# Attributes of the last layer kept in SBUF, sums cleared by fours, first records of the plain passes loaded a stage ahead

## What was changed

`k.conv` becomes a list of 25 SBUF pieces of four windows each, laid over buffers that are spent by the last pass (the source side's attribute sums, the sort's row numbers, the window numbers of the source side, the relation layer's inverses, the upper part of `acc`), and a new tensor for the rest. ScalarE copies the weighted attributes from PSUM to these pieces; their stores and fetches, the buffers `kept` and `conv`, and the waits on them are gone. The last stage has four output buffers in place of two. The ring of one-hot tiles in `sum_pass` has five places in place of six. The memset of `acc` in `gine_end` is done by fours, each after its windows were turned. The first four blocks of records of each plain pass are loaded by the SyncE queue in the block of the stage in front, into buffers that are made ahead of it.

```diff
...
         k.raw_src = dram("raw_src", [P, ET, CS])
-        k.conv = dram("conv_rows", [P, W, F])
         k.table_qv = dram("table_qv", [NP, 2 * F])
...
         k.totals = k.banks[:, 0:2, :].rearrange("p b n -> p (b n)")[:, 0:(W + 1) * R].rearrange("p (w r) -> p w r", r=R)
-        k.win = {"dst": k.sb("win_dst", [1, NT], I32), "src": k.sb("win_src", [1, NT], I32)}
+        k.win_src = k.sb("win_src", [P, NT], I32)
+        k.win = {"dst": k.sb("win_dst", [1, NT], I32), "src": k.win_src[0:1, :]}
         k.row_src = k.sb("row_src", [P, ET], I32)
...
         k.s_par, k.s_bias, k.s_etr, k.s_et, k.s_ec, k.s_spent = (k.sem(f"s_{n}") for n in ("par", "bias", "etr", "et", "ec", "spent"))
-        k.s_parked = [k.sem(f"s_parked{i}") for i in range(2)]
         k.s_agg, k.s_aggt = k.sem("s_agg"), k.sem("s_aggt")
...
         attention_to_relation(k)
+        k.recs = {}
         k.more = {s: k.sb(f"more_{s}", [P, W + 1, MORE[s]]) for s in SIDES}
...
         relation_pass(k, "src")
-        gine_tables(k)
-        sum_pass(k, "src")
+        with ExitStack() as second:
+            k.recs["src"] = second.enter_context(nc.sbuf_tensor("recs_src", [P, NREC, BT, CS], F32))
+            gine_tables(k)
+            sum_pass(k, "src")
+        k.recs["dst"] = k.sb("recs_dst", [P, NREC, BT, CD])
         gine_end(k)
+        wide4 = lambda flat: [flat[:, i:i + G4 * F].rearrange("p (n f) -> p n f", f=F) for i in range(0, flat.shape[1] - G4 * F + 1, G4 * F)]
+        spent = [k.more["src"][:, :, :].rearrange("p w n -> p (w n)"), k.row_src[:, :].bitcast(F32), k.win_src[:, :].bitcast(F32),
+                 k.inverse[:, :, :].rearrange("p w r -> p (w r)"), k.inverse3[:, :, :, :].rearrange("p w i r -> p (w i r)").bitcast(F32),
+                 k.acc_flat[:, (W + 1) * F:]]
+        old = [four for flat in spent for four in wide4(flat)]
+        rest = k.sb("conv", [P, W - G4 * len(old), F])
+        k.conv = old + [rest[:, w:min(w + G4, rest.shape[1]), :] for w in range(0, rest.shape[1], G4)]
         sum_pass(k, "dst")
...
+def load_ahead(k, e, s):
+    for c in range(NREC):
+        e.dma_start(k.recs[s][:, c, :, :], k.rec[s][:, c * BT:(c + 1) * BT, :]).then_inc(k.s_rec[c], 16)
 class Stream:
...
         def sync(e):
+            load_ahead(k, e, "src")
             for c in range(chunks):
...
         lone, ids = {n: sb(f"lone_{n}", [P, 2, F]) for n in ("sync", "scalar")}, {n: sb(f"ids_{n}", [1, 2, P], I32) for n in ("sync", "scalar")}
-        st = Stream(k, side, sb("recs", [P, NREC, BT, COLS[side]]), sb("far", [P, RING, GT, F]), lone, ids)
-        HOT = 6
+        st = Stream(k, side, k.recs[side], sb("far", [P, RING, GT, F]), lone, ids)
+        HOT = 5
         hot = sb("hot", [P, HOT, GT, P])
...
         et = sb("et", [n_more, 2, G4 * P])
-        kept = None if gine else sb("kept", [P, 2, G4 * P])
...
                     e.wait_ge(k.s_product, p0 + (c - NREC + 1) * RG)
-                st.load(e, c)
+                    st.load(e, c)
                 if c:
                     single_rows(c - 1)
-                if not gine and c >= 7 and (c - 7) % 4 == 0:
-                    j = (c - 7) // 4
-                    w0, n = WIN4[j]
-                    e.wait_ge(k.s_spent, f0 + j + 1)
-                    e.dma_start(k.conv[:, w0:w0 + n, :], kept[:, j % 2, 0:n * P]).then_inc(k.s_parked[j % 2], 16)
             single_rows(BLOCKS - 1)
-            if not gine:
-                for b in range(2):
-                    e.wait_ge(k.s_parked[b], 16 * len(range(b, len(WIN4), 2)))
...
                     e.wait_ge(k.s_ec, f0 + j + 1)
-                    if j >= 2:
-                        e.wait_ge(k.s_parked[b], 16 * (j // 2))
-                    e.copy(kept[:, b, 0:m], k.psum[6 + b][:, 0:m]).then_inc(k.s_spent, 1)
+                    e.copy(k.conv[j], k.psum[6 + b][:, 0:m].rearrange("p (n f) -> p n f", f=F)).then_inc(k.s_spent, 1)
...
             e.dma_start(w2[:, :, :], a["L2_gnn_W2"].rearrange("(c p) f -> p c f", p=P)).then_inc(k.s_par, 16)
+            load_ahead(k, e, "dst")
             def fetch(j):
...
-            e.wait_ge(k.s_agg, fours_n)
-            e.memset(k.acc_flat[:, 0:(W + 1) * F], 0.0)
+            for j, (w0, n) in enumerate(WIN4):
+                e.wait_ge(k.s_agg, j + 1)
+                e.memset(k.acc[:, w0:w0 + n, :], 0.0)
+            e.memset(k.acc[:, W:W + 1, :], 0.0)
...
         aggt = sb("aggt", [P, 2, G4 * P])
-        conv = sb("conv", [P, 2, G4, F])
-        rows = sb("rows", [P, 2, G4, F])
+        rows = sb("rows", [P, 4, G4, F])
         s_lin, s_whole, s_sum = (k.sem(f"s_v_{n}") for n in ("lin", "whole", "sum"))
...
-        out0 = [16 * len(range(b, len(WIN4), 2)) for b in range(2)]
-        in0 = [16 * len(range((b + 2) % 4, len(WIN4), 4)) for b in range(2)]
+        gone = [*k.s_rows_out, *k.s_rows_in[2:]]
+        gone0 = [16 * len(range(b, len(WIN4), 2)) for b in range(2)] + [16 * len(range((b + 2) % 4, len(WIN4), 4)) for b in (2, 3)]
         out = k.out.rearrange("(w p) f -> p w f", p=P)
...
             e.dma_start(w3[:, :], a["L3_gnn_W"]).then_inc(k.s_par, 16)
-            def fetch(j):
-                w0, n = WIN4[j]
-                if j >= 2:
-                    e.wait_ge(s_whole, j - 1)
-                e.dma_start(conv[:, j % 2, 0:n, :], k.conv[:, w0:w0 + n, :]).then_inc(k.s_rows_in[j % 2], 16)
-            fetch(0)
-            fetch(1)
             for j, (w0, n) in enumerate(WIN4):
-                if j + 2 < len(WIN4):
-                    fetch(j + 2)
                 e.wait_ge(s_sum, j + 1)
-                e.dma_start(out[:, w0:w0 + n, :], rows[:, j % 2, 0:n, :]).then_inc(k.s_rows_out[j % 2], 16)
-            for b in range(2):
-                e.wait_ge(k.s_rows_out[b], out0[b] + 16 * len(range(b, len(WIN4), 2)))
+                e.dma_start(out[:, w0:w0 + n, :], rows[:, j % 4, 0:n, :]).then_inc(gone[j % 4], 16)
+            for b in range(4):
+                e.wait_ge(gone[b], gone0[b] + 16 * len(range(b, len(WIN4), 4)))
...
             for j, (w0, n) in enumerate(WIN4):
-                b, mine = j % 2, conv[:, j % 2, 0:n, :]
+                b = j % 4
                 e.wait_ge(s_lin, j + 1)
-                e.wait_ge(k.s_rows_in[j % 2], in0[j % 2] + 16 * (j // 2 + 1))
-                if j >= 2:
-                    e.wait_ge(k.s_rows_out[b], out0[b] + 16 * (j // 2))
-                e.tensor_tensor(rows[:, b, 0:n, :], mine, k.psum[4 + j % 4][:, 0:n * P].rearrange("p (n f) -> p n f", f=F),
+                if j >= 4:
+                    e.wait_ge(gone[b], gone0[b] + 16 * (j // 4))
+                e.tensor_tensor(rows[:, b, 0:n, :], k.conv[j], k.psum[4 + j % 4][:, 0:n * P].rearrange("p (n f) -> p n f", f=F),
                                 ALU.add).then_inc(s_whole, 1)
...
```

## What the kernel has to compute

```python
# layer 2 (GINE); ei holds the edges and a loop for each node
edge_emb = ea @ W_edge + b_edge                      # 16 attributes an edge
h = x[ei[1]] + edge_emb
agg = jax.ops.segment_sum(h, ei[0], num_segments=n)
h1 = agg @ W1 + b1                                   # 128 -> 256
mean, var = jnp.mean(h1, axis=0), ...                # over all nodes
h1 = jax.nn.relu(gamma * (h1 - mean) * jax.lax.rsqrt(var + BN_EPS) + beta)
return h1 @ W2 + b2
# layer 3 (edge convolution)
transformed = nodeFeatures @ W + b
edgeMsg = edgeFeatures @ We + be                     # 6 attributes an edge
aggregated = jax.ops.segment_sum(transformed[src] + edgeMsg, dst, ...)
return jax.nn.relu(aggregated)
# each layer: h = relu(layernorm(x)); x = x + layer(h)
```

## Baseline

| | before |
|---|---|
| median of 3 runs | 15097.61 us (15036.07 to 15100.59) |
| profiled execution, its time | 15048.15 us |
| profiled execution, span | 15046.4 us |
| GpSimd busy | 11040.0 us (73%) |
| DVE busy | 9777.3 us (65%) |
| TensorE matmul busy | 8799.8 us (58%) |
| ScalarE busy | 2786.0 us (19%) |
| granted TensorE clock, mean | 0.656 |
| DMA | 1005.24 MB, mean 67 GB/s |

### Profiler output for the unedited kernel

The page is one execution under the profiler, slowest core; times in us unless marked ns, Lnnn a source line. Parts: engine busy times, 40 slices in busy tenths (PEclk is TensorE's granted clock), DMA queues, the critical chain, the costliest instruction groups (busy, mean ns, idle before and its releaser), DMA issues. The chain is left out here.

```text
span 15046.4 us, 271687 instructions
## 1 busy us (share of the span) xinstructions
PE 8799.8 (58%) x56575; PEld 6746.2 (45%) x56575; DVE 9777.3 (65%) x34050; ACT 2786.0 (19%) x7303; POOL 11040.0 (73%) x11322
## 2 busy tenths in 40 slices
PE   6766667777777777555555555555344444544444
PEld 2212226666666666244444444444333333433334
DVE  8877777888888788866666677777533333433333
ACT  0011114444444443421111111111100000200000
POOL 4777767777777777777777777777677776577776
PEclk8876669999999999755555555555555555655555
DMA  2011122222222222422222222222222222322223
GB/s 85 7 42 50 53 64 70 69 69 69 70 68 70 69 69 67 155 82 59 59 59 59 58 63 63 63 63 63 68 64 63 63 64 69 112 63 61 62 62 84
DMA packets 741583, 1005.24 MB, mean 67 GB/s; under 512 B 272537, under 2 KB 535954, under 8 KB 739826
## 3 DMA queue, kind: packets, MB, share of 16 engines
q0 software_dynamic: 387968, 670.55, 17.1%
q1 hardware_dynamic: 331986, 313.98, 6.8%
q10 hardware_dynamic: 20000, 3.33, 0.1%
HBM read 801.67 MB, written 185.28 MB: 66 GB/s over the span
## 5 line engine op out<-in xcount | busy, mean ns | idle before, releaser
L1827 DVE TENSOR_TENSOR acc<-banks,acc 128x128 f32 x3328 | 969.6, 291 | 2599.9 <-PE banks L1785 2232.1
L657 POOL DMA_INDIRECT rec_dst<-stage_dst_sort,row_dst_sort x1563 | 1565.5, 1002 | 645.7 <-issue 474.7
L783 POOL DMA_INDIRECT far_att<-table_qv,recs_att x1664 | 1628.2, 978 | 521.4 <-issue 506.8
L783 POOL DMA_INDIRECT far_sum_dst<-table_h,recs_sum_dst x1613 | 1560.6, 968 | 580.4 <-issue 491.7
L783 POOL DMA_INDIRECT far_sum_src<-table_h,recs_sum_src x1613 | 1557.1, 965 | 563.6 <-issue 491.8
L783 POOL DMA_INDIRECT far_rel_src<-table_xw,recs_rel_src x1638 | 1571.6, 959 | 508.1 <-issue 493.5
L783 POOL DMA_INDIRECT far_rel_dst<-table_xw,recs_rel_dst x1638 | 1557.2, 951 | 510.1 <-issue 494.2
L1605 DVE TENSOR_TENSOR acc<-banks,acc 128x128 f32 x3328 | 969.7, 291 | 1115.4 <-PE banks L1531 996.3
L919 POOL DMA_INDIRECT rec_src<-moved_att,row_src x1248 | 1243.4, 996 | 397.1 <-issue 380.1
L1785 PE MATMUL banks<-far_sum_src,hot_sum_src 128*128 128x128 f32 x3226 | 827.7, 438 | 1200.9 <-DVE hot_sum_src L1818 851.8
L1785 PE MATMUL banks<-far_sum_dst,hot_sum_dst 128*128 128x128 f32 x3226 | 824.2, 436 | 1152.1 <-DVE hot_sum_dst L1818 930.1
(11 more groups left out here) (332 smaller groups left out, 21490.4 us busy)
## 6 DMA issues: line engine op xcount, KB each, us to landing
lone_sync_rel_dst<-table_xw SPq DMA_DIRECT2D x3328, 0.5 KB
lone_sync_rel_src<-table_xw SPq DMA_DIRECT2D x3328, 0.5 KB
lone_sync_sum_src<-table_h SPq DMA_DIRECT2D x3328, 0.5 KB
lone_sync_sum_dst<-table_h SPq DMA_DIRECT2D x3328, 0.5 KB
lone_scalar_sum_src<-table_h ACTq DMA_DIRECT2D x3200, 0.5 KB
lone_scalar_sum_dst<-table_h ACTq DMA_DIRECT2D x3200, 0.5 KB
table_xw<-xw_rel_tables SPq DMA_DIRECT2D x98, 512.0 KB, 2.8
far_att<-table_qv,recs_att POOLq DMA_INDIRECT x1664
```

The source lines that it names most:

```text
L657: e.indirect_dma_start(out=flat_dst, out_offset=bass.IndirectOffsetOnAxis(ap=row["dst"][:, c + i:c + i + 1], axis=0), in_=stage["dst"][:, ...
L783: e.indirect_dma_start(out=self.far[:, g % RING, t, :], out_offset=None, in_=table, in_offset=bass.IndirectOffsetOnAxis(ap=index, axis=0)) ...
L1827: e.tensor_tensor(acc[:, bass.ds(at[t], 1), :], sums[g0 % 4][:, t:t + 1, :], acc[:, bass.ds(at[t], 1), :], ALU.add).then_inc(k.s_sum, 1)
```

## On the chip

New time over old: 0.9978, so close to no change.

| | before | after |
|---|---|---|
| median of 9 runs | 15092.79 us (15036.07 to 15100.59) | 15056.49 us (15038.98 to 15061.15) |
| profiled execution, its time | 15048.15 us | 15055.83 us |
| profiled execution, span | 15046.4 us | 15054.0 us |
| DMA in the whole span | 1005.24 MB | 992.39 MB |

The ratio is 0.9978, with an interval of 0.9968 to 0.9989: 36 us fewer between the medians. The two profiled executions stand the other way round, by 7.6 us, so the spans can't be compared as wholes; each stage has to be read by itself.

A forecast was written before the change was run, and what follows sets the result against it. GpSimd's gathers were taken to pace the two plain sum passes, and two output buffers the last stage. Gains of 5.3 + 3.6 + 2.5 + 22.5 = 34 us off 15097.6, centred a little lower, gave 15052 us, range 15000 to 15090.

The forecast's parts named there:

- two output buffers paced the last stage: Last stage, 64 us: DVE's addition waits for a store to free its buffer 22 times, 22.9 us in all.
- that term: Last stage: four buffers and no fetch leave DVE's 1.42 us a turn, 35.5 us in place of 58, so 22.5 goes.
- The heads: Starts of the source and last sum passes: records loaded ahead bring the first gather about 5.3 and 3.6 us earlier.
- The clearing: Memset of the sums, 10.66 us, held a 3.68 us DVE operation; by fours earlier saves about 3.5 us, 2.5 counted.
- The 1 us given back: Clearing by fours: 1 us taken off its gain for small memsets beside a first half that TensorE paces.
- the ring of five: One-hot tiles in both plain sum passes: five places for six cost nothing, as DVE has already waited for that product.
- the 25 stores taken from the last pass: Last sum pass: stores of weighted attributes (6.4 MB) leave it; gather pace is the same without them, at most 3 us.
- The way to slower: Both sum passes: moved buffers make each gather 25 ns longer, 81 us, ending at 15145 us; slower was given 0.04.
- The sum: Whole kernel: heads, clearing and last stage, 5.3 + 3.6 + 2.5 + 22.5 = 34 us, or 0.23%.
- the three runs of before: Kernel before: its runs lie 64 us apart, median near the upper end, so the centre was put below 15097.6 - 34.

## Afterwards

### Why the prediction held, and where its terms were off

**The main cause.** The 36 us (15092.79 to 15056.49) come mainly from the last stage: from the last gather to the end it took 74.5 us before and 49.6 after, 24.9 us less. Before, both streams of that stage (windows are handled four at a time, in 25 turns), the fetches of weighted attributes and the stores of the output, ran through rings of two buffers, and a buffer came free only when its DMA had landed, 3.1 us after issue for a store. The change takes the fetches away and makes the output ring four deep. Neither alone is enough. From DVE's first addition to its last operation the stage took 58.3 us before; with four output buffers and the fetches kept 55.9; with the fetches gone and two output buffers 47.0; with both 33.4.

**What held the stage up.** The prediction said that two output buffers paced the last stage, with stores sharing the DMA engines with fetches of equal size. The first part holds. The second is true but weaker: a store landed in 2.2 us at the median without the fetches, 3.1 with them. The traffic was no limit at 207 GB/s, because with four output and four fetch buffers the same two streams moved at 315 GB/s and the stretch took 37.9 us. So 20.4 of the 24.9 us could be had with the attributes still in DRAM, by depth in both rings; that they stay in SBUF adds the last 4.5.

**The size of that term.** Predicted: 22.5 us, from 1.42 us a turn, DVE's two operations one after the other. Measured: 24.9 us, 1.33 us a turn. The turn was mis-sized by 0.09 us, 25 times, and the stretch before was taken as 58 us where it is 58.3. DVE starts the next addition 0.61 us after its second operation began, though that lasts 0.69, and TensorE's products and transposes (0.89 + 0.44 us in the chain of waits) set the same 1.33.

**The heads.** Predicted 5.3 and 3.6 us for the records of the source and last pass loaded a stage earlier. The first gather moved from 5.87 to 0.66 us and from 3.99 to 0.66 us after its stage began: 5.2 and 3.3 us. With the loads put back in their own stages they stood at 6.0 and 4.0 us again. The traces give no sign that it is lost later: GpSimd's gathers pace the passes, and the issue time between them is 491.7 us in both kernels. No timing shows that it reaches the end: the whole change with one memset put back took 15018.15 us in its one run (kernel before 15037.83), the last stage changed alone 15017.07 (before 15036.52).

**The clearing.** Predicted 3.5 us for a small DVE operation that ended with the memset, less 1 us for the small memsets: 2.5. The operation went from 3.68 to 0.17 us, and the block between the two sum passes from 159.77 to 155.43 us, 4.3 less. With one memset put back alone the block took 160.4 us and the operation 3.69. So 3.5 of the 4.3 us are this operation. The other 0.8 lie in front of it, up to the last window turned: that part took 64.4 and 63.6 us here, and 62.7 to 65.1 over the six kernels with one memset, so they are not shown to be the clearing's. The 1 us given back was a mis-sized term: the memsets by fours (0.53 us each) cost nothing that the traces show. DVE's copies and statistics kept their lengths beside them, 0.67 and 1.29 us for two. The Trainium skill, "SBUF — State Buffer", section "Who interferes with whom", says that the port pair of DVE and GpSimd is an exclusive lock, which copy and `tensor_scalar` can need and an operation with one SBUF input outside the two-port modes does not. By that rule a `tensor_scalar` stands still until the memset is over, and the batch norm statistics run on if they are outside those modes; the trace agrees, 3.68 us against 0.17, and 1.29 us for two statistics under the memset as without it.

**What costs nothing.** The prediction left the ring of five out of the sum, since DVE had already waited for the product it asks for; with that ring alone the time was 1.0002 of the kernel before (0.9993 to 1.0012). The prediction gave the 25 stores taken from the last pass 3 us at most; that pass took 2051.4 us before and 2052.3 after. But over all eight traces it took 2035.2 to 2051.4 us with the stores and 2036.1 to 2052.7 without, so 3 us could not be seen. The way to slower, gathers 25 ns longer, did not come: 968 ns before and after in the last pass. In the source pass the mean rose from 965 to 975 ns in the one profile, but that pass took 2041.7 us in another kernel with the same loads ahead and ring, so it is scatter.

**The sum.** 24.9 + 5.2 + 3.3 + 4.3 = 37.7 us from the traces, 36.3 between the medians, 34 predicted. The time was put at 15052 us and came out at 15056.49. That the two are so close is partly luck: the forecast stood 12 us below 15097.6 - 34, as the three runs of before were taken to lie high, and the median of nine was only 5 us lower. The interval of the ratio (0.9968 to 0.9989) reaches from 17 to 48 us, so the timing proves the sum no closer than that. With the last stage alone changed, the ratio was 0.9986 (0.9976 to 0.9995), 21 us, where its term is 25; the split of the rest rests on local times, and it is not shown that all of it reaches the whole time. What makes whole executions of one kernel differ by up to 64 us, and the median of the kernel before by 56 us between the two places where it was timed, was not tried and stays open; in the profile of the changed kernel all four relation and sum passes had a median gather of 947 ns, the two that are not touched too, in the other profiles 944.

### What to carry to other kernels

For a stage that streams through DMA rings, work out for each ring the time that a buffer is held (operations on it and the landing of its DMA) over its depth; compare the largest with the time that each engine needs for a turn. The larger one sets the turn, and deepening one ring alone can just hand the wait to the next, as it did here (58.3 to 55.9 us). Before putting a tensor in SBUF to save its traffic, see whether the DMA engines were full: here 207 GB/s was a latency limit, and rings of four gave most of the gain. When executions scatter by more than the gain, compare stage by stage and use the untouched stages as a measure of the scatter.

### What the runs showed of the hardware

- Landing and rate: a store of 256 KB landed in 2.2 us at the median with up to two stores in flight and no fetches, 3.1 us with two output and two fetch buffers (207 GB/s), 4.0 with four and two (217 GB/s), 4.5 with four and four, where the DMA engines were full (a share of 1.02) at 315 GB/s. The Trainium skill, "DMA: Bandwidth & Descriptors", section "Anatomy of one DMA — SWDGE (gpsimd) path", puts a DMA that GpSimd issues at about 2.0 us and its bytes over 436 GB/s, which is an estimate of 2.6 us for this size; the 2.2 us measured here are of stores that SyncE issues, and lie below it.
- An operation of DVE on two columns waited for a GpSimd memset to the end, 3.68 us in place of 0.17, while ScalarE waited for it; the same memset in 24 pieces of 0.53 us and two shorter ones, ahead of that operation, cost nothing that can be seen.
